# The inverse root of a normalization moved to ScalarE, and two reorderings at the end of a transformer block

## The edit

- For tiles 0 to 12 of the stream ScalarE takes the square root of the variance and VectorE the reciprocal, in the tile's own turn instead of the next one; GpSimd keeps its power chain for tiles 13 to 15. GpSimd splits the two weights at the start of the stream instead of after tile 7.
- The last tile's two copies (which also give the sums for the mean) stand between the two halves of block 2's first GELUs instead of behind both. The global context's steps stand ahead of the layers of the blocks, with VectorE's mean between its two halves.
- In the last three block steps ScalarE forms the affine part of the coupling too, step 10 of 0 to 11 uses bank 4 instead of bank 0, block 0 is transposed back before step 10's last layer, and the adds to the output of blocks 1 to 3 stand behind all updates.

```diff
+        BY_ROOT = NT - 3
...
-                e.wait_ge(rstd_ready, t + 1)
-
-            for t in range(8):
-                rstd(t)
-                if t in TL_AT:
-                    low1(TL_AT[t], TL_AT[t])
+                e.wait_ge(rstd_ready, t - BY_ROOT + 1)
+
             e.wait_ge(ld_ff, FF_LOADS * 16)
             for i, (w, wh_, wl_) in enumerate(((w1, w1h, w1l), (w2, w2h, w2l))):
...
-            for t in range(8, NT):
+            low1(0, 0)
+            low1(1, 1)
+            for t in range(BY_ROOT, NT):
                 rstd(t)
...
# ScalarE, the loop over the tiles
+                if t < BY_ROOT:
+                    e.wait_ge(bn2_ready, t + 1)
+                    a.activation(lsb[:, t % 2, :], mvb[:, t % 2, 1:2], ACT.Sqrt, bias=eps_t[:, 0:1]).then_inc(ln2_sqrt, 1)
                 if t >= 2:
                     transposed(t - 2)
...
             gelu3(0)
             gelu2(1)
-            gelu1(2)
+            gelu1(2, (0,))
             transposed(NT - 1)
+            gelu1(2, (1,))
+            context(0)
             tanh(0)
-            context(0)
+            high1(3, 3, 0)
+            context(1)
             gelu3(1)
-            context(1)
-            high1(3, 3, 0)
+            high1(3, 3, 1)
+            context(2)
             gelu2(2)
-            context(2)
-            high1(3, 3, 1)
             gelu1(3)
...
-            for n in range(CYCLES * NB, CYCLES * NB + 3):
-                for late, layer in ((3, tanh), (2, gelu3), (1, gelu2)):
-                    if n - late < CYCLES * NB:
-                        layer(n - late)
+            def coupling(n):
+
+                at = end_bank(n)
+                e.wait_ge(l_done[3], n + 1)
+                a.activation(bank(at), bank(at), ACT.Tanh, bias=halfb[:, 0:1], scale=0.5).then_inc(a_done[3], 1)
+                e.wait_ge(a_done[3], n + 1)
+                a.activation(bank(at), bank(at), ACT.Identity, bias=cpl[:, 1:2], scale=cpl[:, 0:1]).then_inc(cp_act, 1)
+
+            end = CYCLES * NB
+            gelu3(end - 2)
+            coupling(end - 3)
+            gelu2(end - 1)
+            coupling(end - 2)
+            gelu3(end - 1)
+            coupling(end - 1)
...
# TensorE
             stream_transpose(NT - 1)
-            e.wait_ge(tt_copied, 2 * NT - 2)
+            context(0)
             layer4(0, 0)
-            context(0)
+            context(1)
             layer3(1, 1)
-            context(1)
+            context(2)
             layer2(2, 2)
-            context(2)
             layer1(3, 3)
...
             end = CYCLES * NB
+            layer3(end - 2, 2)
             layer4(end - 3, 1)
-            layer3(end - 2, 2)
             layer2(end - 1, 3)
-            layer4(end - 2, 2)
             stream_back(0)
+            layer4(end - 2, 2, end_bank(end - 2))
             layer3(end - 1, 3)
             layer4(end - 1, 3)
...
# VectorE
             def norm2(t):
                 at_least(e, x2_ready, t - 1)
-                e.wait_ge(rstd_ready, t + 1)
+                if t < BY_ROOT:
+                    e.wait_ge(ln2_sqrt, t + 1)
+                    fd.inc(v.reciprocal(lrb[:, t % 2, :], lsb[:, t % 2, :]))
+                    fd.wait(e)
+                else:
+                    e.wait_ge(rstd_ready, t - BY_ROOT + 1)
...
-                if 1 <= t < NT - 1:
+                if t == NT - 2:
                     norm2(t - 1)
                 if t + 2 < NT:
                     low(t + 2)
+                if t < BY_ROOT:
+                    norm2(t)
...
             norm2(NT - 1)
-            low_h1(2)
+            low_h1(2, (0,))
             e.wait_ge(tt_copied, 2 * NT)
...
+            low_h1(2, (1,))
             low0(3, 3)
...
+            def last_update(n, b):
+
+                sl = slice(BLK * b, BLK * (b + 1))
+                at = end_bank(n)
+                e.wait_ge(cp_act, b)
+                e.wait_ge(t0_new, n)
+                v.tensor_tensor(bank(1), bank(at), TT[:, 1, sl], ALU.mult).then_inc(du_ready, 1)
+                e.wait_ge(t1_new, n)
+                v.tensor_tensor(dw[:, :], bank(at), TT[:, 0, sl], ALU.mult).then_inc(dw_ready, 1)
+                e.wait_ge(du_ready, n + 1)
+                v.tensor_tensor(TT[:, 0, sl], bank(1), TT[:, 0, sl], ALU.add).then_inc(t0_new, 1)
+
+            end = CYCLES * NB
+            last_update(end - 3, 1)
+            add_back(0)
+            last_update(end - 2, 2)
+            last_update(end - 1, 3)
             for b in range(1, NB):
-                update((CYCLES - 1) * NB + b, b)
-                add_back(b - 1)
-            add_back(NB - 1)
+                add_back(b)
```

More of the change, by code:

```diff
@@ L220, in tower @@
         nbb = sb("nbb", [P, 2, 1], F32)
+        lsb = sb("lsb", [P, 2, 1], F32)
         veb = sb("veb", [P, 1], F32)
@@ L299, in tower @@
         proj_done, h_added, bn2_ready, rstd_ready, ln2_ready = (sem(n) for n in ("proj_done", "h_added", "bn2_ready", "rstd_ready", "ln2_ready"))
+        ln2_sqrt, cp_act = sem("ln2_sqrt"), sem("cp_act")
         x2_ready, x2t_done, tt_copied = sem("x2_ready"), sem("x2t_done"), sem("tt_copied")
@@ L345, in proj_bank, with end_bank @@
             return bank(3 - t % 2)
+        def end_bank(n):
+            return 4 if n == CYCLES * NB - 2 else 0
         def turn_bank(t):
@@ L1411, in layer3, with layer4 @@
                 pe.matmul(bank(7), w3[:, :], h2[:, :], start=True, stop=True).then_inc(l_done[2], 1)
-            def layer4(n, b):
+            def layer4(n, b, at=0):
                 e.wait_ge(a_done[2], n + 1)
-                at_least(e, dw_ready, n)
-                pe.matmul(bank(0), w4[:, :], h3[:, :], start=True, stop=True).then_inc(l_done[3], 1)
+                if at:
+                    e.wait_ge(h1l_ready, 2 * CYCLES * NB)
+                else:
+                    at_least(e, dw_ready, n - (n == CYCLES * NB - 1))
+                pe.matmul(bank(at), w4[:, :], h3[:, :], start=True, stop=True).then_inc(l_done[3], 1)
             def stream_back(b):
@@ L1668, in low0, with low_h1 @@
                 v.tensor_tensor(TL[:, 0, sl], TT[:, 0, sl], TH[:, 0, sl].bitcast(F32), ALU.subtract).then_inc(tl_ready[0], 1)
-            def low_h1(n):
-                for half in range(2):
+            def low_h1(n, halves=(0, 1)):
+                for half in halves:
                     e.wait_ge(a_done[0], n * 2 + half + 1)
```

## What the kernel has to compute

```python
def _layernorm(x, axis=-1, eps=1e-05):
    m = jnp.mean(x, axis=axis, keepdims=True)
    v = jnp.var(x, axis=axis, keepdims=True)
    return (x - m) / jnp.sqrt(v + eps)
...
def _coupling_net(h, w1, b1, w2, b2, w3, b3, w4, b4):
    h = _gelu(h @ w1 + b1)        # 256 -> 256
    h = _gelu(h @ w2 + b2)        # 256 -> 128
    h = _gelu(h @ w3 + b3)        # 128 -> 64
    return jax.nn.sigmoid(h @ w4 + b4)   # 64 -> 1
...
global_context = x.mean(axis=1, keepdims=True)
gf = _global_net(global_context, gc_w1, gc_b1, gc_w2, gc_b2, gc_w3, gc_b3)
out = x
for _ in range(NUM_CYCLES):
    tf = _coupling_net(out, cn_w1, cn_b1, cn_w2, cn_b2, cn_w3, cn_b3, cn_w4, cn_b4)
    combined = 0.7 * gf + 0.3 * tf
    coupling = BASE_COUPLING + adaptive_range * (combined - 0.5) * 2.0
    out = out + coupling * _twist(out)
return out
...
h = h + _L0_attn_ref(_layernorm(h, axis=-1), ...)
h = h + _L0_ffn_ref(_layernorm(h, axis=-1), ...)
```

## Baseline

| what | value |
|---|---|
| median of 3 runs | 1025.65 us (1023.79 to 1025.9) |
| profiled execution, its own time | 1024.84 us |
| its span in the trace | 1022.9 us |
| busy: TensorE, VectorE, ScalarE, GpSimd | 968.3, 855.5, 676.2, 624.6 us |
| TensorE busy in 872 to 903 us | 30.78 of 31.00 us |
| TensorE busy in 903 to 912 us | 6.02 of 9.00 us |
| TensorE busy in 935 to 950.1 us | 11.42 of 15.10 us |
| TensorE busy in 950.1 to 1000.3 us | 50.16 of 50.20 us |
| TensorE busy in 1000.3 to 1022.9 us | 11.85 of 22.60 us (3.15 + 8.70) |
| period of a tile, 885 to 900 us (from one transpose to the next) | 3.09 us |
| a table load of ScalarE | 1.28 us |

### Profiler output for the unedited kernel

One profiled execution on the slowest core, in us unless ns is written; L12 is line 12 of the kernel. 1 busy time (PEld: TensorE's weight loads), 2 busy tenths in 40 slices (PEclk: granted clock), 3 DMA queues, 4 the chain that ended last, 5 costly groups with the idle time before them and its releaser, 6 DMA issues.

```text
span 1022.9 us, 21281 instructions
## 1 busy us (share of the span) xinstructions
PE 968.3 (95%) x7730; PEld 589.8 (58%) x7730; DVE 855.5 (84%) x1681; ACT 676.2 (66%) x1143; POOL 624.6 (61%) x644
## 2 busy tenths in 40 slices
PE   3999999969999999999999999999999999988995
PEld 2778787744545445445445555544544545987663
DVE  6788888887899899799799789799799887673776
ACT  4577777744666666666766666666666677567893
POOL 5888896644655654754655655656656568683442
PEclk8999999988999999999999999999999999999998
DMA  4244455494015014112202402401411100100002
GB/s 168 78 155 135 134 157 164 154 260 113 16 46 128 17 43 112 37 42 89 59 22 73 96 22 63 106 22 50 104 32 48 58 2 1 25 1 0 1 1 82
DMA packets 89872, 74.63 MB, mean 73 GB/s; under 512 B 7320, under 2 KB 85128, under 8 KB 89768
## 3 DMA queue, kind: packets, MB, share of 16 engines
q1 hardware_dynamic: 87655, 69.07, 23.7%
q0 software_dynamic: 1536, 2.11, 0.8%
q10 hardware_dynamic: 576, 2.10, 0.5%
HBM read 46.64 MB, written 27.61 MB: 73 GB/s over the span
## 4 chain that ended last, share of the span: by engine, by line
PE 61%; DVE 12%; POOL 11%; issue 10%; ACT 3%; DMA 2%; SPq 1%; POOLq 0%; DVEq 0%; ACTq 0%
PE PS L1253 19%; PE PS L1234 10%; PE PS L1288 9%; PE PS L1293 9%; DVE acc L456 3%; PE PS L1354 3%; DVE mxp L1593 3%; PE PS L1265 3%; POOL KT L750 2%; PE PS L1379 2%; DVE PS L1590 2%; PE PS L1365 2%; POOL E L642 1%; DMA E<-L_tok_special_table_dram,spec_ids 1%; PE PS L1291 1%
## 5 line engine op out<-in xcount | busy, mean ns | idle before, releaser
L1010 ACT ACTIVATE PB<-PS,bts 128x512 f32<-128x512 f32 (+3 forms) x640 | 382.1, 621 | 170.2 <-PE PS L1293 157.9
L456 POOL TENSOR_TENSOR acc<-acc,PB 128x512 f32<-128x512 f32 (+3 forms) x304 | 330.8, 1100 | 147.4 <-ACT PB L1010 143.1
L1593 DVE TENSOR_REDUCE mxp<-PS 128x1 f32<-128x512 f32 x384 | 257.5, 685 | 69.0 <-PE PS L1234 68.9
L1253 PE MATMUL PS<-PB,V 128*64 128x512 f32 (+3 forms) x1280 | 288.9, 529 | 0.0
L1234 PE MATMUL PS<-A,BM 128*64 128x512 f16 (+3 forms) x1280 | 228.0, 356 | 10.3 <-DVE mxp L1593 5.7
L1288 PE MATMUL PS<-B,A 128*64 128x512 f16 (+3 forms) x1280 | 229.5, 349 | 1.5 <-DVE mxp L1593 1.2
L1293 PE MATMUL PS<-B,A 128*64 128x512 f16 (+3 forms) x1280 | 229.6, 349 | 0.0
L456 DVE TENSOR_TENSOR acc<-acc,PB 128x512 f32<-128x512 f32 (+1 forms) x208 | 174.5, 839 | 5.5 <-ACT PB L1010 5.1
L1288 PEld LDWEIGHTS PS<-B,A 128*64 128x64 f16 x1280 | 78.3, 110 | 93.4 <-issue 55.0
L1590 DVE CUSTOM_DVE_ANT_0 PS<-PS,mask_m 128x128 f32<-128x128 f32 (+3 forms) x256 | 123.7, 494 | 1.7 <-PE PS L1234 1.3
L1293 PEld LDWEIGHTS PS<-B,A 128*64 128x64 f16 x1280 | 77.2, 111 | 69.8 <-issue 40.5
(11 more groups left out here) (215 smaller groups left out, 1434.2 us busy)
## 6 DMA issues: line engine op xcount, KB each, us to landing
v_d<-VS SPq DMA_DIRECT2D x16, 512.0 KB, 3.2
qT_d<-STQ SPq DMA_DIRECT2D x8, 1024.0 KB, 5.7
kT_d<-STK SPq DMA_DIRECT2D x8, 1024.0 KB, 7.3
B<-qT_d SPq DMA_DIRECT2D x32, 256.0 KB, 4.1
A<-kT_d SPq DMA_DIRECT2D x32, 256.0 KB, 2.8
V<-v_d SPq DMA_DIRECT2D x32, 256.0 KB, 3.3
BM<-qT_d SPq DMA_DIRECT2D x32, 128.0 KB, 4.8
B<-qT_d SPq DMA_DIRECT2D x32, 128.0 KB, 3.4
```

What stands on the lines that cost most here:

```text
L456: eng.tensor_tensor(dst, dst, src, ALU.add).then_inc(added(iv, k, hd)[0], 1)
L1010: a.activation(PB[:, unit % P_RING, c0:], s_bank(unit)[:, c0:], ACT.Exp, bias=bts[:, par, hd, s_:s_ + 1], scale=0.125).then_inc(exp_done, 1)
L1253: last = pe.matmul(o_bank(b)[rows, c0:], V[:, j, rows], PB[:, (2 * k + hd) % P_RING, c0:], start=j == 0, stop=j == block_tiles(b) - 1)
L1593: v.tensor_reduce(to, src, AX.X, ALU.max).then_inc(mx_read, 1)
```

## On the chip

Faster: a run takes 0.96% less time than it did.

The changed kernel takes 1014.06 us (median of 4 runs, 1013.42 to 1014.39) beside 1024.72 us for the kernel before: 0.9904 of its time, 95% interval 0.9888 to 0.992. Timed a second time it gave 1013.84 beside 1024.17 us (0.9899, 0.9883 to 0.9916). It is about 1% faster. The spans of the two traces, 1022.9 and 1012.7 us, differ by 10.2 us.

| stretch (from event to event), us | before | after | difference |
|---|---|---|---|
| start to the first projection of the stream | 871.53 | 870.93 | -0.60 |
| stream: to the transposes behind tile 15's projection | 62.85 | 57.54 | -5.31 |
| to the first last-layer behind block 3's first layer | 18.89 | 15.84 | -3.05 |
| block steps: to the last GELU of the first layer, step 11 | 47.11 | 47.17 | +0.06 |
| tail: to the end of the last add to the output | 19.81 | 16.39 | -3.42 |

What follows compares the result with a forecast made beforehand. TensorE was taken to bound the kernel from the first projected tiles to the final update, so only its idle stretches could be won: 4.3 - 0.5 + 3 + 3.5 = about 10.5 us, giving 1015 us, 1012 to 1019.

Steps and rivals of the forecast that it cites:

- The root: Stream: with ScalarE's root and the weight splits out of GpSimd's chain, TensorE's wait and slow products go, about 4.3 us.
- the allowance for the table load and for reciprocals: Stream: a table load and reciprocals making VectorE's queue nearly as long as TensorE's cost up to 1 us; 0.5 summed.
- The last tile: 935 to 950.1 us: copies ahead of two GELUs bring the mean 1.35 us earlier, context steps queue less; 3 us taken.
- The tail: Last updates: a second bank and ScalarE's affine step let them run closer; 3.5 us, by stringing the durations.
- the one that left the store a fixed piece at the end: End of the tail: the final add and the store stay behind the last GpSimd update.
- The feared way to a slower time: Stream: ScalarE reloads tables every tile, thirteen pairs at 1.28 us, adding some 25 us: 1045 us; little weight, slower 0.03.

Runs made afterwards that it cites:

- only the second part: Kernel before with only the last tile's copies between block 2's first GELUs and the context steps ahead of the layers: 1020.69 us beside 1023.08 (0.9972).

## Looking back

### Why the prediction was right, and which of its terms were not

The time was forecast at 1015 us in 1012 to 1019, and 1014.06 was measured. Direction, size and two of the three mechanisms held. Two terms were off and nearly cancel in the traces, so that the sum came out so close is in part luck.

**Main cause.** The largest part of the gain comes from taking the inverse root off GpSimd, whose chain filled TensorE's tile time (2.97 of 3.09 us), so that the two weight splits in the same queue came back as waits of TensorE. With the root moved and the splits put ahead, nothing else, the kernel took 1017.67 us instead of 1023.08, and the stream from the first projection to the last tile's took 57.55 us instead of 62.85, with TensorE busy in every microsecond. It was not that the splits stood together in one place: with the root left on GpSimd and the four split instructions spread over the tiles, TensorE waited 4.6 us in six pieces for normalized tiles (4.4 in four before) and the kernel took 1022.95 us beside 1023.08, no gain. Whether the splits on another engine would have done as well as the root on another engine was not run.

**The root: forecast 3.8 us (4.3 less 0.5), measured 5.3.** The wait of 2.82 us and the slow products behind it (4.36 instead of 2.87 us) went as said. The step that failed is the allowance for the table load and for reciprocals that would fill VectorE's queue: the load (1.28 us, once) and the reciprocals (0.16 us each) cost TensorE nothing, because VectorE and ScalarE kept slack (busy 24.81 and 23.38 of 31.00 us). The forecast also left out smaller delays by the same chain: the transposes of the first tile came 0.39 us late (10.32 us behind the first projection, now 9.93), and one tile ahead of the large gap took 3.41 instead of 3.09 us.

**The last tile: forecast 3 us, measured 3.05 in the trace.** The step was to copy the last tile ahead of two GELU passes, so that the mean and the context steps behind it come earlier. With this part alone the stretch from the transposes behind the last tile's projection to the end of block 3's first layer took 15.81 us instead of 18.89, and the kernel 1020.69 instead of 1023.08 us. Counted from the same transposes, the mean is done 1.14 us earlier (9.46 to 8.32), near the 1.35 that were forecast. The other 1.9 us come between the mean and the end of block 3's first layer: TensorE no longer waits 1.3 us for `TH` (ScalarE's rounded copy of a block), and around these steps its granted clock is 1.00 where it was 0.89.

**The tail: forecast 3.5 us, in the traces 1.3.** The forecast strung up durations, with a second PSUM bank and ScalarE's affine step letting the updates follow closer. That was right up to the last add to the output, which ends 3.42 us earlier after the block steps (16.39 instead of 19.81 us), and TensorE's 3.9 us of waiting for VectorE's products are gone. How much each piece of this part gives was not run, except that the late adds gave nothing: with block 1's adds moved ahead again the same stretch took 15.68 us and the kernel 1013.16 us beside 1013.84. The step that failed is the one that left the store a fixed piece at the end: from the last add to the end it took 4.83 us instead of 2.71, since the last store landed in 4.3 us and not in 2.2 to 2.3. That is not for the adds standing close together: with block 1's adds moved ahead the longest landing was still 4.0 us, and with the root alone changed, the adds as before, it was 4.2. In eight traces a store landed late exactly where one fetch of instructions ran in the last 10 us. That the fetch is the cause is not shown. By medians the tail's part alone gained 3.4 us (2.4 to 5.2), more than its trace shows (1.85), whose execution took 1022.19 us where the median is 1019.67. The changed kernel's eight runs lie between 1012.78 and 1014.39 us, the two traced ones with their late stores at 1014.39 and 1013.81; none is 2 us shorter than these, so its median run probably pays the 2.1 us. How much the old tail costs in an average run the traces do not settle: one kernel with the tail as before needed 19.81 us from the last GELU to the last add, another 22.28.

**The sum.** The terms 4.3 - 0.5 + 3 + 3.5 make 10.3, told as about 10.5. The traces differ by 10.2 us: 5.31 + 3.05 + 1.30 and 0.60 of attention, less 0.06. The root gave 1.5 us more than forecast and the tail 2.2 less. The three parts alone gained 5.4, 2.4 and 3.4 us by medians, 11.2 together, and all at once 10.7 and 10.3: the parts act in stages of their own and add up, as far as can be told when the kernel before was 1023.08 us beside the parts and 1024.72 and 1024.17 beside the whole.

**The feared way to a slower time**, tables reloaded on each tile, did not come: one load for the root stands in the stream, ahead of the first root. Square root, copies and normalizations run on one table there, as in the early stage.

### What to carry to other kernels

An engine that is off the bound but whose chain per tile fills nearly the whole period of the bound engine is part of the bound: here 3.9 us of further work on it returned as waits, standing in one place or spread over four tiles. Compare the chain's length per tile with the period, and read it from tiles where other engines really run beside it, since the same instruction took 0.57 us alone and 1.49 beside VectorE. When the end of a program is shortened, look at the last stores' landing too: here it was 2.3 us in one program and 4.3 in the next.

### What the runs showed of the hardware

- A fetch of instructions (0.02 MB) took about one DMA engine's share for 1 us. In the five programs that had one in their last 10 us a store of 256 KB took 3.6 to 4.3 us to land, in the three others 2.3 at most. In those five the stores that landed before the fetch took 2.1 to 2.4 us. Queue 8 had 61 fetches in the kernel before and 62 in the changed one.
- TensorE's granted clock fell after its waits at the end of the changed kernel. There it waits 3.3 us ahead of block 2's transposes and 0.3 us ahead of block 3's; those last eight run at a granted clock of 0.50 (1.2 GHz) in 1.94 us, where the eight right behind step 11's last layer took 1.04. Two lines show it, the stretch and the instruction:

```profile
1005.00:1007.30 2.30, 1.94 (x8) 1.57 (x8) 1.47 (x4) 0.00 (x0) 0.00 (x0) 0.50 1.03 344
```

```profile
1005.21 1.94 PE L1449 MATMUL PS<-ident,TT 128*128 128x128 f32 x8 [0.34 <-DVE E L1763]
```

- The same tail does not always get the same clock. The kernel with only the second part has the tail as before; in its trace the two stretches below ran at 0.74, and the last GELU to the last add took 22.28 us at 0.77 (996.1 to 1018.3 us), where the trace of before has 19.81 us at 0.91 (1000.4 to 1020.2 us).

```profile
1005.00:1011.00 6.00, 3.94 (x11) 2.09 (x10) 3.56 (x7) 1.35 (x2) 1.26 (x1) 0.74 0.26 87
1011.00:1018.00 7.00, 3.68 (x19) 2.48 (x17) 5.88 (x10) 0.00 (x0) 1.27 (x1) 0.74 0.45 150
```
